# State-space layer: the padded rows of the low-rank steps zeroed by a DMA instead of by a memset of GpSimd

### What is the reference?

```python
x = x + 0.5 * _L0_ffn_ref(_layernorm(x), ...)      # experts
x = x + _L0_attn_ref(_layernorm(x), ...)           # state-space layer, of which:
    xz = x @ W_in
    u, z = jnp.split(xz, 2, axis=-1)
    uc = jax.nn.silu(conv_b + sum(up[:, k:k + Tlen, :] * conv_w[:, k] for k in range(4)))
    proj = uc @ W_xproj
    dt, Bm, Cm = jnp.split(proj, [8, 24], axis=-1)
    delta = jax.nn.softplus(dt @ W_dt + b_dt)
    # h = exp(delta * A) * h + delta * B * uc;  y = C . h   (scan over 1024 steps)
```

### What does the change do?

The memset on GpSimd goes, with its wait for the eighth weighting. SP issues in its place a DMA that writes zeros, read from `zero`, to rows 25 to 127 of `dts` in pieces of 128 words, behind the sixth weighting and ahead of its wait for `gated`. ScalarE's first copy into `dts` waits for this DMA.

```diff
@@ SP
             experts(0, 0)
+            sp_.wait_ge(sem("y_sum"), 6)
+            pad = dts[LOW - 96:P, :, :].rearrange("p b (k w) -> p (b k) w", w=P)
+            sp_.dma_start(pad, zero[LOW - 96:P, 0:P].unsqueeze(1).to_broadcast([P - LOW + 96, TILES, P])).then_inc(sem("ones"), 16)
             sp_.wait_ge(sem("gated"), CHUNKS)
             clear(disp[1], "disp_zero")
             clear(ytok[1], "ytok_zero")
@@ GpSimd
             experts(0, 0)
 
-            pool.wait_ge(sem("y_sum"), CHUNKS)
-            pool.memset(dts[:, :, :], 0.0).then_inc(sem("ones"), 1)
-
             def step_size(v):
@@ ScalarE, low_rank
                 if below(v, 1):
-                    act.wait_ge(sem("ones"), 8)
+                    act.wait_ge(sem("ones"), 7 + 16)
                 act.activation(dts[0:LOW - 96, ds(b, 1), CHUNK * h:CHUNK * (h + 1)].rearrange("p a t -> p (a t)"),
                                pbank(6 + h)[96:LOW, :], ACT.Copy).then_inc(sem("dts"), 1)
```

### What did one profiled run look like?

The page is one execution under the profiler, slowest core; times in us unless marked ns, Lnnn a source line. Parts: engine busy times, 40 slices in busy tenths (PEclk is TensorE's granted clock), DMA queues, the critical chain, the costliest instruction groups (busy, mean ns, idle before and its releaser), DMA issues.

```text
span 2226.6 us, 24267 instructions
## 1 busy us (share of the span) xinstructions
PE 1872.2 (84%) x6046; PEld 908.5 (41%) x6046; DVE 1664.2 (75%) x2148; ACT 1181.6 (53%) x2820; POOL 1231.5 (55%) x796
## 2 busy tenths in 40 slices
PE   4099686888888834987999899998987999999998
PEld 3067532333333513764333344443343433344443
DVE  7033588999999841328999958886697999958886
ACT  2322186555555341217999754432456999953332
POOL 4635208999999574543999700000885999900000
PEclk9999898999999957989999999998899999999999
DMA  8123384544545122334000000000640300000000
GB/s 269 56 78 105 106 141 130 173 170 174 176 177 172 62 69 63 98 119 115 0 0 0 1 1 1 0 0 19 184 140 19 83 0 0 0 1 5 10 8 16
DMA packets 102321, 163.63 MB, mean 73 GB/s; under 512 B 11009, under 2 KB 65844, under 8 KB 102114
## 3 DMA queue, kind: packets, MB, share of 16 engines
q1 hardware_dynamic: 94050, 146.41, 22.0%
q0 software_dynamic: 8192, 16.30, 2.1%
HBM read 125.09 MB, written 38.14 MB: 73 GB/s over the span
## 4 chain that ended last, share of the span: by engine, by line
PE 41%; DVE 25%; issue 13%; POOL 13%; ACT 3%; DMA 3%; POOLq 0%; DVEq 0%; SPq 0%; ACTq 0%
PE ps L1990 10%; PE ps L1722 5%; PE ps L1735 5%; DVE arena L1508 5%; PE ps L1936 4%; PE ps L1927 3%; DVE arena L1446 3%; POOL slot_inputs L526 3%; PE ps L1861 3%; DVE arena L1452 3%; PE ps L2018 3%; DVE arena L1444 3%; POOL arena L600 2%; POOL arena L575 2%; DVE arena L1391 2%
## 5 line engine op out<-in xcount | busy, mean ns | idle before, releaser
L1936 PE MATMUL ps<-arena 128*128 128x512 f32 x512 | 250.8, 613 | 15.6 <-POOL arena L600 15.5
L608 POOL TENSOR_TENSOR arena<-arena 128x864 f32<-128x864 f32 x128 | 210.1, 1642 | 83.5 <-DVE arena L1444 80.0
L1927 PE MATMUL ps<-c_phiT,arena 128*128 128x512 f32 x512 | 244.8, 602 | 5.5 <-DVE arena L1446 3.5
L1990 PE MATMUL ps<-XT,c_phiT 128*128 (+1 forms) x512 | 244.5, 595 | 3.9 <-DVE arena L1484 3.9
L600 POOL TENSOR_TENSOR arena<-arena 128x1024 f32<-128x1024 f32 x128 | 246.6, 1928 | 0.0
L2018 PE MATMUL ps<-arena 128*128 128x512 f32 x512 | 226.3, 600 | 10.7 <-DVE arena L1514 10.7
L638 POOL TENSOR_TENSOR arena<-arena 128x1024 f32<-128x1024 f32 x32 | 63.7, 2000 | 296.3 <-DMA arena<-value_rows 296.2
L538 POOL DMA_INDIRECT token_outputs<-arena x128 | 124.3, 971 | 146.3 <-DVE arena L1283 112.0
L890 ACT ACTIVATE arena<-arena 128x32 f32<-128x32 f32 x640 | 195.7, 311 | 0.0
L1391 DVE TENSOR_TENSOR_SCAN arena<-ps,arena 128x1024 f32<-128x1024 f32 x84 | 187.9, 2274 | 6.4 <-POOL arena L570 6.2
L1861 PE MATMUL ps<-arena,c_ident 128*128 128x512 f32 x336 | 161.0, 601 | 28.4 <-POOL arena L575 28.4
(11 more groups left out here) (234 smaller groups left out, 3704.8 us busy)
## 6 DMA issues: line engine op xcount, KB each, us to landing
arena<-input_gates SPq DMA_DIRECT2D x128, 512.0 KB, 3.9
arena<-value_rows SPq DMA_DIRECT2D x32, 512.0 KB, 4.7
arena<-slot_inputs SPq DMA_DIRECT2D x32, 258.0 KB, 2.8
arena<-in_L_ffn_w SPq DMA_DIRECT2D x32, 256.0 KB, 3.6
arena<-token_outputs SPq DMA_DIRECT2D x16, 512.0 KB, 6.5
slot_inputs<-arena SPq DMA_DIRECT2D x1, 4128.0 KB, 13.4
slot_inputs<-zero SPq DMA_DIRECT2D x1, 4128.0 KB, 33.7
token_outputs<-arena SPq DMA_DIRECT2D x1, 4096.0 KB
```

The source lines that it names most:

```text
L608: pool.tensor_tensor(Ed[:, r, PSLOT * NA:].rearrange("p (n q) -> p n q", q=PSLOT), Lc[:, r, PSLOT * NA:].rearrange("p (n q) -> p n q", q=P ...
L1927: ins = pe.matmul(pbank(2 * h + c), xts[:, r // 2, :], phiT[:, at:at + CHUNK], start=True, stop=True)
L1936: ins = pe.matmul(pbank(4 + 2 * h + c), xns[:, r // 2, :], Dd[:, r, CHUNK * c:CHUNK * (c + 1)], start=start, stop=stop, skip_group_check=True)
L1990: ins = pe.matmul(pbank(t % 4), phiT[:, P * t:P * (t + 1)], xt(b, c), start=True, stop=without_m)
```

### What were the times without the change?

| | |
|---|---|
| time, median of 3 | 2226.71 us |
| the profiled execution: its own time, span | 2228.37 us, 2226.6 us |
| busy: TensorE, VectorE, ScalarE, GpSimd | 84%, 75%, 53%, 55% |
| mean granted clock of TensorE | 0.956 |
| sixth weighting ends (TensorE, L1770) | 262.8 us |
| chain that ended last, DMA share | 3% |

### What did the forecast say?

The stretch was taken as bound by a VectorE, TensorE and ScalarE relay, with everything behind shifting along. Gains of 3.27 and 1.74 us, 5.0 together, entered as 2226.7 - 4.9 = 2221.8 us, range 2219.6 to 2224.0.

### Faster or slower?

Change in run time: +3.1%.

The kernel after takes 2295.70 us (median of 8 runs, 2294.47 to 2295.92) against 2226.49 us before: a ratio of 1.0309, with a 95% interval of 1.0298 to 1.0320. It is 69.2 us slower; 2221.8 us was forecast.

What follows compares the result with a forecast made beforehand.

Steps and rivals of the forecast that it cites:

- 14 us at the rate of the later clearing store (122 GB/s): Added 1.69 MB DMA, issued at 262.8 us on idle queues, lands near 277 us; ScalarE's first low-rank copy needn't wait.
- The memset isn't free, 3.3 us: Between first expert layer and state-space layer, GpSimd's memset holds up VectorE's normalising; removing it gives TensorE back 3.27 us.
- TensorE's clock gives back another 1.7 us: Projection matmuls after the idle gap return from half to full clock, 3.62 to 1.88 us, gaining 1.74 us.
- the last sum of the prediction took 4.9: Whole kernel: 2226.7 - 4.9 = 2221.8 us, though the two gains were put at 5.0 us together.
- The rival named for the other side: DMA shares queues with two 4 MB clears, lands near 305 us; ScalarE waits some 22 us, about 2244 us; slower 0.06.

### Why was the prediction right or wrong?

- **The main cause of the 69.2 us: the DMA of 103 rows ran on one of the 16 DMA engines.** The prediction held that it needs 14 us at the rate of the later clearing store (122 GB/s) and lands near 277 us, so that ScalarE needn't wait. That step failed. The DMA moved 1.69 MB at 19 GB/s with a DMA share of 0.08 and was issued at 262.0 us; ScalarE's first copy into the low-rank rows waited 73.2 us for it, until 354.7 us, and everything behind moved with it. The rate of a store with 128 rows was carried to a DMA whose 103 rows don't divide the same way. (The KB of that store's row are 1024 bytes, so its rate is 125 GB/s; that changes the 14 us by half a microsecond.) For a DMA that is spread over all engines the price was about right: with 112 rows it took 11.7 us.
- **What showed it.** With 112 rows in place of 103, more bytes, the DMA took 11.7 us at 246 GB/s and the kernel 2223.69 us. With the same 103 rows in two DMAs of 7 and 96 rows there was no wait, and 2221.89 us. With 106 rows the rate was 38 GB/s, the DMA share 0.15, the wait 29.2 us and the time 2250.9 us: two engines. That the first row of each DMA decides (25, 22 and 16 here) would fit these three as well, but the DMA of 7 rows, which starts at row 25 like the one of 103, had a share of 0.36. 103 is a prime, 106 is 2 x 53, 112 is 7 x 16. The Trainium skill, in DMA: Bandwidth & Descriptors, section "Why a DMA increments its semaphore by 16 and not by 1", states the rule for a DMA that SyncE issues: the largest number up to 16 that divides the slowest dimension of both sides. By that rule 103, 106 and 112 rows have 1, 2 and 16 engines, and their 19, 38 and 246 GB/s and shares of 0.08, 0.15 and 1.05 agree with it; 7 rows have 7, and a share of 0.36, nearly six sixteenths, is near it. The rate didn't go by the number of engines alone: 16 of them gave 13 times the rate of one, and the 7 rows moved at 41 GB/s, not at 7 x 19.
- **The memset isn't free, 3.3 us: right.** The reading was that VectorE stands still while GpSimd writes 128 x 4096 words, since four of its instructions took 4.35 us beside the 3.54 us memset and 1.08 us in the chunk before. Without the memset they take 1.08 us, with a DMA in its place or with nothing. That VectorE was held up by the memset is shown by this; by what way is not. It was the last of the four that was held: the first three had started before the memset, and one of the line's 160 instructions took 3611 ns, where the median is 340 and, without the memset, the longest is below 600 (duration in ns, min/median/max). VectorE's next instruction, the residual sum, took 3.36 us instead of 0.68 behind it:

```profile
L1141 DVE TENSOR_SCALAR stage<-X,ln_s x160: 313/340/3611, 8.3 to 1550.2; 128x128 f32<-128x128 f32 x136, 128x128 f32 x24
```

- **TensorE's clock gives back another 1.7 us: right.** With the gap of nearly 4 us in front of it gone, the projection's four matmuls take 1.88 us instead of 3.62, and the granted clock between 268 and 272 us is 1.00 in the kernel with 112 rows, where it was 0.50 from 273 to 275 us before. Together the stretch up to ScalarE's first convolution tap is 5.0 us shorter (5.25 us instead of 10.28), as the two gains add up to (the last sum of the prediction took 4.9). By the whole kernel's time, with nothing zeroed at all, it is 4.1 us (2222.64 us, interval of the gain 2.0 to 6.2), and with the DMA of 112 rows 3.1 us (0.9 to 5.1). So with the DMA spread over the engines the change would have saved 3.1 us, 1.9 us short of the forecast of 2221.8 us and inside its range.
- **The rival named for the other side had the right place and the wrong mechanism.** It said that the DMA shares the queues with the two 4 MB clears and lands near 305 us, for 2244 us in all. ScalarE's copy was indeed where it hurt, but not through sharing: the DMA moved alone at 19 GB/s until the clears started near 350 us (the issue of the first took 80.83 us), and with 112 rows, where the first clear is issued nearly 5 us before the landing, the DMA still lands in 11.7 us.

### What carries over to other kernels?

Count the rows of a DMA before its bytes: on a DMA of SyncE nine rows more were a factor of 13 in its rate (103 rows 19 GB/s, 112 rows 246 GB/s), so widen it to a multiple of 16 where the extra rows are overwritten anyway, or split it so that nearly all rows lie in such a part (7 and 96 rows left no wait here). A rate read from one DMA, like the 122 GB/s here, can't be carried to another without asking over how many engines each is spread; a DMA share near 0.07 while nothing else moves was the sign of a DMA on one. A memset on an engine with nothing else to do isn't free if it stands beside VectorE's work on the chain: here 3.5 us of it cost 5.0 us in its stretch.

### What did the runs show of the hardware that was not expected?

- DMA engines used go with the divisors of the number of rows: 103 rows 19 GB/s (share 0.08), 106 rows 38 GB/s (0.15), 112 rows 246 GB/s (1.05). The share shows the engines, the rate doesn't alone: 7 rows had a share of 0.36 at 41 GB/s.
- A slow DMA also holds up the issue of the next one on the same queue: the first clear's issue took 80.83 us behind 103 rows, 37.42 us behind 106, 0.60 us behind 112. From the timeline with 106 rows:

```profile
262.06 0.87 SPq L453 DMA_DIRECT2D arena<-zero  x1
268.90 37.42 SPq L394 DMA_DIRECT2D slot_inputs<-zero  x1
```

With 112 rows:

```profile
268.09 0.60 SPq L394 DMA_DIRECT2D slot_inputs<-zero  x1
```

It isn't a matter of one engine alone: in the kernel before, the second clear's issue took 23.89 us behind the first clear, which landed 33.7 us after its own issue:

```profile
273.00 23.89 SPq L394 DMA_DIRECT2D token_outputs<-zero  x1
```

- A memset of GpSimd (3.54 us) held one instruction of VectorE for nearly its whole length (3.61 us instead of 0.34), where a slowdown in proportion might have been thought of.
